# Relu rows spread by TensorE in more steps of a DLRM kernel, with the gathers' let-go, the loads' order and GpSimd's tiles set anew

## The chip, the cores and the metric

One core of one Trainium2 chip runs the whole kernel. The time is the device time of one execution in microseconds; the median of three runs stands for the kernel. TensorE is PE in the profile (PEld is its weight load), VectorE is DVE, ScalarE is ACT, GpSimd is POOL, SyncE is SP.

## The reference

512 samples with 32 fields each look up rows of 16 numbers in 32 tables (`tbl_f[ids[:, f]]`). Three layers of a compressed interaction network follow, then a small tower:

```python
x0 = xk = e                       # (512, 32, 16), gathered from 32 tables
for W in (W0, W1, W2):            # (32, 32, 64), (32, 64, 64), (32, 64, 64)
    xk = relu(einsum('bmd,bhd,mhk->bkd', x0, xk, W))
    outs.append(sum(xk, axis=2))  # 64 numbers a sample and layer
h = concatenate(outs + [dense_ctx], axis=1)      # (512, 208)
h = maximum(h @ W_top1 + b_top1, 0)              # (512, 512)
h = maximum(h @ W_top2 + b_top2, 0)              # (512, 256)
y = h @ W_top3                                   # (512, 1)
```

All in float32.

## The kernel before

**Blocks and steps.** The batch is cut into eight pairs of 64 samples. The first two pairs are cut once more, so there are ten blocks: 0 to 3 are narrow (512 columns of sample and dimension), 4 to 9 wide (1024 columns). A step is (layer, block); there are 30, in the order `BEGUN`. The two streams, even and odd pairs, have buffers of their own (`own`, `rotated`, `fields`, `hidden`).

**A step of layer 1 or 2.** The 64 relu rows of the layer before form two halves g of 32 rows. Each half, with every row repeated for four fields, is the one factor of eight products with the tiles of `fields`: 16 tiles of 128 rows in all. VectorE makes most of them, two or three to a product (`vz`, a ring of nine places); GpSimd makes the last `POOL_TILES[step]` of the second half (`pz`, a ring of four). TensorE contracts every tile with the weights into `acc` (L1025), `contract` adds one to `vz_used` or `pz_used` when a product's tiles are contracted. A step of layer 0 takes four tiles of `rotated` (or, in blocks 0 to 3, products with rows that TensorE turned, L969 and L992) and one product `oz` of GpSimd (L715, contracted at L1021). ScalarE takes the relu out of `acc` (L907); VectorE sums over the dimension (L841).

**How the relu rows reach the next layer.** VectorE reads its factor from PSUM (`factor`, a ring of three), GpSimd from SBUF (`hidden`). There are two ways. The *relay*: ScalarE issues two DMAs for each half, which write the rows four times into `hidden` (L918), and then copies `hidden` into `factor` (L876, "put"). The *spread*: TensorE multiplies the relu rows by a matrix of ones and zeros straight into `factor` (L955, `spread`). A step in `SPREAD` has both halves spread, four short matmuls on 32 rows each, and no relay; where GpSimd has tiles in it, ScalarE copies the second half from `factor` to `hidden` (L890). A step in `HALF` has the first half spread by two matmuls and the second relayed. Any other step has both halves relayed. A spread stands in TensorE's order behind the VectorE unit `spread_after(step, 0)`, which for a full one waits until both banks are free.

**The gathers.** GpSimd issues 128 indirect DMAs (L705), 16 for each pair, between its products: `GATHERS_IN[step][u]` says how many stand ahead of product u of a step. Each can be held further: `PACED[i]` is the count of `vz_used` for which gather i waits, `BEHIND_SPREAD[i]` a count of spreads (`factor_spread`). Both are waits in GpSimd's queue, so the products behind them wait too.

```python
if i in PACED:
    pool.wait_ge(vz_used, PACED[i])
if i in BEHIND_SPREAD:
    pool.wait_ge(factor_spread, BEHIND_SPREAD[i])
```

**The loads.** SyncE goes through `LOADS` in order: `scratch` writes gathered rows to DRAM when all 16 (or 8) have landed, `operands` loads `own`, `opposite` and the four `rotated` tiles of layer 0, `fields` loads the eight tiles of a block, each with the waits for the buffer's last readers.

After the last step the tower runs on TensorE, ScalarE and VectorE.

## Time and profile before

| what | us |
|---|---|
| median of 3 runs | 358.06 |
| lowest and highest | 357.75, 360.45 |
| profiled execution, its own time | 359.77 |
| its span, first to last instruction | 357.9 |
| PE, DVE, POOL, ACT busy | 312.5, 282.3, 246.4, 49.3 |

The profile is of one execution. Every time in a row counts from the start of its span. The records of matmuls carry a modelled end. A contraction of one tile is four records: two matmuls, each in two passes.

### The profile page before, as it was taken

Reading aid. Unit: us, or ns where it says so; the run is one execution under the profiler, and the core shown is the slowest. Engines: PE = TensorE matmul, PEld = TensorE weight load, DVE = VectorE, ACT = ScalarE, POOL = GpSimd, SP = SyncE. Lnnn points to the kernel's source line nnn. Section 1 sums busy time; section 2 is a strip of 40 time slices with the busy share of each in tenths; the row PEclk is TensorE's granted clock in tenths of the full one; section 3 lists DMA queues with packets and bytes.
Section 4 is the critical chain, followed back from the end, with each engine's and each line's share of the span. In section 5 each row is a group of like instructions: output and inputs, shape, how many; then the busy total and the mean of one; then the engine's idle time right before and its main releaser. Section 6 shows DMA issues by size and latency. Waiting matters only on the chain.

```text
span 357.9 us, 4669 instructions
## 1 busy us (share of the span) xinstructions
PE 312.5 (87%) x1798; PEld 128.4 (36%) x1798; DVE 282.3 (79%) x172; ACT 49.3 (14%) x70; POOL 246.4 (69%) x195
## 2 busy tenths in 40 slices
PE   0379777987878698998899999998999999999997
PEld 0345344543434235323233233332333333333334
DVE  0038496769589797999899899999999879999321
ACT  1010011011011111011022220121022111220011
POOL 5656556656657668859997997896997669719400
PEclk9996998999899899999999999999999999999999
DMA  6164744734976981959688979683599998050000
GB/s 198 45 215 138 216 114 108 215 69 119 311 220 174 325 306 28 316 190 332 205 289 282 289 232 314 196 281 64 175 321 363 304 287 201 33 133 0 2 0 0
DMA packets 34160, 68.09 MB, mean 190 GB/s; under 512 B 5722, under 2 KB 14938, under 8 KB 34138
## 3 DMA queue, kind: packets, MB, share of 16 engines
q1 hardware_dynamic: 23418, 56.77, 48.1%
q10 hardware_dynamic: 6624, 9.96, 9.4%
q0 software_dynamic: 4096, 1.06, 3.5%
q8 instruction: 14, 0.23, 0.3%
q14 instruction: 8, 0.07, 0.1%
HBM read 55.51 MB, written 2.03 MB: 161 GB/s over the span
## 4 chain that ended last, share of the span: by engine, by line
PE 58%; POOL 20%; issue 11%; DVE 7%; DMA 3%; ACT 0%; DVEq 0%; ACTq 0%; SPq 0%; POOLq 0%
PE acc L1025 48%; POOL gathered L705 12%; POOL pz L732 7%; DVE vz L791 6%; DMA hidden<-relu_out 2%; PE factor L955 2%; PE factor L1037 2%; PE factor L992 1%; PE acc L1021 1%; PE factor L1032 1%; PE factor L969 1%; PE factor L1044 1%; DMA gathered<-in_table,index 1%; POOL oz L715 1%; DVE vz L826 1%
## 5 line engine op out<-in xcount | busy, mean ns | idle before, releaser
L1025 PE MATMUL acc<-vz,w_sb 128*64 128x512 f32 (+1 forms) x1232 | 233.6, 517 | 20.4 <-DVE vz L791 9.8
L791 DVE TENSOR_TENSOR vz<-fields_sb,factor 128x1024 f32<-128x1024 f32 (+3 forms) x113 | 230.8, 2093 | 23.5 <-PE acc L1025 13.7
L705 POOL DMA_INDIRECT gathered<-in_table,index x128 | 121.9, 953 | 66.6 <-issue 28.3
L1025 PEld LDWEIGHTS acc<-vz,w_sb 128*64 128x64 f32 x1232 | 89.3, 143 | 148.4 <-issue 111.3
L732 POOL TENSOR_TENSOR pz<-fields_sb,hidden 128x1024 f32<-128x1024 f32 (+1 forms) x52 | 118.0, 2293 | 19.1 <-DMA hidden<-relu_out 10.0
L1025 PE MATMUL acc<-pz,w_sb 128*64 128x512 f32 (+1 forms) x208 | 51.0, 580 | 2.7 <-POOL pz L732 2.7
L907 ACT ACTIVATE relu_out<-acc 128x512 f32<-128x512 f32 (+1 forms) x30 | 15.4, 513 | 175.3 <-PE acc L1025 111.6
L876 ACT ACTIVATE factor<-hidden 128x1024 f32<-128x1024 f32 (+1 forms) x23 | 20.1, 879 | 65.0 <-DMA hidden<-relu_out 30.5
L791 DVE TENSOR_TENSOR vz<-rotated,factor 128x2048 f32<-128x2048 f32 x12 | 26.9, 2280 | 0.0
L1025 PEld LDWEIGHTS acc<-pz,w_sb 128*64 128x64 f32 x208 | 14.5, 137 | 32.8 <-issue 23.2
L841 DVE TENSOR_REDUCE feats<-relu_out 128x32 f32<-128x512 f32 (+1 forms) x30 | 17.2, 573 | 9.4 <-ACT relu_out L907 7.7
L992 PE MATMUL factor<-gathered,unit_sb 32*128 32x128 f32 x8 | 1.6, 492 | 15.0 <-DMA gathered<-in_table,index 15.0
L955 PE MATMUL factor<-relu_out,unit_sb 32*128 32x512 f32 (+1 forms) x68 | 11.0, 539 | 2.4 <-issue 1.9
L831 DVE TENSOR_TENSOR vz<-own,factor 128x1024 f32<-128x1024 f32 x4 | 4.7, 1218 | 7.3 <-PE acc L1025 7.3
L1021 PE MATMUL acc<-oz,w0c_sb 128*64 128x256 f32 (+1 forms) x72 | 8.7, 366 | 1.8 <-POOL oz L715 1.8
L808 DVE TENSOR_TENSOR vz<-own,factor 128x512 f32<-128x512 f32 x2 | 1.4, 683 | 10.0 <-PE factor L992 10.0
L876 ACT ACTIVATE factor<-own 128x1024 f32<-128x1024 f32 x6 | 6.2, 1026 | 11.1 <-issue 7.8
L1021 PEld LDWEIGHTS acc<-oz,w0c_sb 128*64 128x64 f32 x72 | 5.0, 147 | 7.2 <-POOL oz L715 3.5
L890 ACT ACTIVATE hidden<-factor 128x1024 f32<-128x1024 f32 (+1 forms) x4 | 3.7, 916 | 25.5 <-PE factor L955 13.8
L955 PEld LDWEIGHTS factor<-relu_out,unit_sb 32*128 32x128 f32 x68 | 3.7, 183 | 9.5 <-issue 8.7
L760 DVE TENSOR_TENSOR w_sb<-vz 128x256 f32<-128x256 f32 x1 | 0.4, 426 | 8.3 <-DMA w0c_sb<-in_w0c 8.3
L855 DVE TENSOR_SCALAR vz<-factor,bt_sb 128x512 f32<-128x512 f32 x2 | 1.5, 751 | 6.7 <-PE factor L1044 6.7
(37 smaller groups left out, 60.3 us busy)
## 6 DMA issues: line engine op xcount, KB each, us to landing
fields_sb<-fields SPq DMA_DIRECT2D x48, 512.0 KB
rotated<-fields SPq DMA_DIRECT2D x24, 512.0 KB
fields_sb<-fields SPq DMA_DIRECT2D x32, 256.0 KB
hidden<-relu_out ACTq DMA_DIRECT2D x30, 256.0 KB, 5.1
own<-fields SPq DMA_DIRECT2D x6, 512.0 KB
gathered<-in_table,index POOLq DMA_INDIRECT x128
hidden<-relu_out ACTq DMA_DIRECT2D x16, 128.0 KB
fields<-gathered SPq DMA_DIRECT2D x6, 256.0 KB, 3.9
```

Source lines behind the costliest of these rows:

```text
L705: nc.gpsimd.indirect_dma_start(gathered[:, pair % GRING, j, :], None, table, bass.IndirectOffsetOnAxis(ap=index[:, i:i + 1], axis=0)).then ...
L732: nc.gpsimd.tensor_tensor(pz[:, at % PRING, 0:cols], fields[s][:, t, col:col + cols], hidden_of(step, g), ALU.mult).then_inc(pz_ready, 1)
L791: nc.vector.tensor_tensor(vz[:, at:at + nt, 0:cols].rearrange("p t (a n) -> p t a n", n=half), src[:, t:t + nt, col:col + cols].rearrange( ...
L831: nc.vector.tensor_tensor(made.rearrange("p t (q x) -> p t q x", q=QUART), whole.rearrange("p (q x) -> p q x", q=QUART)[:, None, :, :] .br ...
L841: nc.vector.tensor_reduce(feats[layer][:, pair, first:first + count], relu_of(step).rearrange("p (b d) -> p b d", d=DIM), op=ALU.add, axis ...
L876: nc.scalar.activation(factor_of(step, g), src.rearrange("p (a n) -> p a n", a=2), ACT.Copy).then_inc(factor_put, 1)
L907: nc.scalar.activation(relu_of(step), acc[:, n % 2, 0:half], ACT.Relu).then_inc(relu_done, 1)
L955: last = nc.tensor.matmul(factor_of(step, g)[:, ab, :], unit_sb[row:row + HROWS, :], relu_of(before)[row:row + HROWS, :], start=True, stop ...
L992: last = nc.tensor.matmul(slot_of(step, held)[:, ab, wave * quarter:(wave + 1) * quarter], by, rows[row, :], start=True, stop=True)
L1021: last = nc.tensor.matmul(acc_of(step, q // 2)[:, part], w0c_sb[:, by_field(b), q, :], quarters, start=False, stop=q % 2 == 1)
L1025: last = nc.tensor.matmul(acc_of(step, ab), w_sb[layer][:, kt, :], z[:, ab * half:(ab + 1) * half], start=start and j == 0, stop=stop and ...
L1037: return nc.tensor.matmul(to, wt2_sb[:, k, m * P:(m + 1) * P], rows, start=k == 0, stop=k == F_TOP1 // P - 1)
```

## The change

`SPREAD` goes from five steps to ten: (2,1), relayed before, and (2,0), (2,2), (1,3), (1,7), half spread before. `HALF` goes from seven to five: (1,2), (2,4), (2,7) stay, (2,5) and (1,1) are new. `BEHIND_SPREAD` is emptied, so a gather waits for `vz_used` alone. The tables `POOL_TILES`, `GATHERS_IN`, `PACED` and `LOADS` are set anew; the order of the steps and all functions stay as they are. Two narrow tiles go from VectorE to GpSimd ((1,1) and (2,3)), so VectorE has 135 products instead of 137 and the numbers in `PACED` count in the new numbering. The reflow of `BEGUN`, whose content is the same, is left out.

```diff
@@ -71,31 +71,32 @@
 BURST = (1, 2, 3)
 
 
-SPREAD = [(1, 0), (2, 3), (1, 4), (1, 5), (1, 9)]
-
-
-HALF = [(2, 0), (1, 2), (2, 2), (1, 3), (2, 4), (1, 7), (2, 7)]
-
-
-POOL_TILES = {(1, 0): 0, (2, 0): 0, (1, 1): 1, (2, 1): 0, (1, 2): 0, (2, 2): 0, (1, 3): 0, (2, 3): 3, (1, 4): 1,
-    (1, 5): 5, (2, 4): 3, (2, 5): 4, (1, 6): 4, (1, 7): 3, (2, 6): 4, (2, 7): 5, (1, 8): 6, (1, 9): 4, (2, 8): 3,
-    (2, 9): 6}
+SPREAD = [(1, 0), (2, 3), (1, 4), (1, 5), (1, 9), (2, 1), (1, 7), (2, 2), (1, 3), (2, 0)]
+
+
+HALF = [(1, 2), (2, 4), (2, 7), (2, 5), (1, 1)]
+
+
+POOL_TILES = {(1, 0): 0, (2, 0): 0, (1, 1): 2, (2, 1): 0, (1, 2): 0, (2, 2): 0, (1, 3): 0, (2, 3): 4, (1, 4): 1, (1,
+    5): 5, (2, 4): 3, (2, 5): 3, (1, 6): 4, (1, 7): 3, (2, 6): 6, (2, 7): 5, (1, 8): 5, (1, 9): 4, (2, 8): 4, (2,
+    9): 5}
 
 FIRST_GATHERS = 21
-GATHERS_IN = {(0, 1): (2,), (0, 2): (11,), (1, 1): (1,), (0, 3): (7,), (0, 4): (24,), (0, 5): (15,), (2, 3): (2,
-    0, 1), (1, 4): (2,), (1, 5): (10, 0, 0, 2, 0), (2, 4): (3, 0, 0), (0, 6): (2,), (2, 5): (7, 0, 0, 0), (1, 6):
-    (0, 1, 0, 2), (1, 7): (3, 4, 0), (0, 8): (8,)}
-
-
-PACED = {12: 1, 13: 2, 14: 4, 17: 5, 18: 6, 19: 7, 20: 8, 22: 9, 24: 11, 25: 14, 26: 15, 28: 16, 29: 17, 30: 18,
-    31: 19, 33: 20, 36: 24, 37: 25, 38: 26, 39: 27, 40: 28, 43: 30, 44: 31, 45: 32, 46: 33, 47: 34, 48: 36, 49:
-    37, 51: 38, 53: 40, 54: 41, 56: 43, 57: 44, 59: 45, 60: 46, 61: 47, 62: 48, 63: 49, 64: 51, 67: 53, 68: 54,
-    69: 55, 70: 57, 71: 58, 73: 59, 74: 60, 75: 61, 78: 62, 79: 63, 82: 64, 85: 69, 87: 71, 88: 72, 91: 73, 93:
-    74, 97: 78, 99: 80, 102: 83, 104: 84, 106: 85, 107: 86, 109: 87, 112: 96, 114: 97, 117: 99, 119: 100, 121:
-    102, 122: 103, 125: 104, 126: 105, 127: 106}
-
-
-BEHIND_SPREAD = {10: 1, 11: 3, 15: 4, 24: 5, 26: 6, 36: 7, 43: 8, 45: 9, 55: 10, 61: 11, 80: 12, 85: 13, 93: 14}
+GATHERS_IN = {(0, 1): (5,), (0, 2): (12,), (1, 1): (0, 0), (0, 3): (6,), (0, 4): (23,), (0, 5): (15,), (2, 3): (0,
+    0, 2, 1), (1, 4): (2,), (1, 5): (9, 2, 0, 0, 0), (2, 4): (0, 4, 0), (0, 6): (1,), (2, 5): (7, 0, 0), (0, 7):
+    (0,), (1, 6): (1, 1, 0, 1), (1, 7): (5, 1, 2), (0, 8): (7,), (2, 6): (0, 0, 0, 0, 0, 0), (2, 7): (0, 0, 0, 0,
+    0), (0, 9): (0,), (1, 8): (0, 0, 0, 0, 0), (1, 9): (0, 0, 0, 0), (2, 8): (0, 0, 0, 0), (2, 9): (0, 0, 0, 0, 0)}
+
+
+PACED = {14: 1, 15: 2, 17: 3, 18: 4, 20: 5, 22: 6, 23: 7, 25: 8, 26: 11, 27: 13, 30: 14, 31: 16, 32: 17, 34: 18, 36:
+    19, 37: 20, 38: 23, 39: 24, 40: 25, 41: 26, 42: 27, 44: 28, 45: 29, 46: 30, 47: 32, 48: 33, 49: 34, 51: 35, 52:
+    36, 53: 37, 54: 38, 55: 39, 56: 40, 57: 41, 58: 42, 60: 44, 61: 45, 62: 46, 63: 47, 64: 48, 66: 49, 67: 50, 68:
+    52, 69: 53, 70: 54, 71: 55, 73: 56, 74: 57, 75: 58, 77: 59, 79: 60, 82: 63, 83: 64, 84: 66, 85: 67, 87: 69, 90:
+    70, 92: 71, 95: 72, 96: 74, 98: 77, 100: 78, 102: 80, 103: 81, 106: 82, 108: 83, 109: 84, 110: 87, 111: 89, 112:
+    92, 113: 93, 115: 94, 117: 95, 118: 96, 119: 97, 120: 98, 121: 99, 123: 100, 126: 101, 127: 102}
+
+
+BEHIND_SPREAD = {}
 
 AFTER_ROW = (8,)
 
@@ -114,11 +115,11 @@
 IN_FLIGHT = 3
 IN_FLIGHT_DIRECT = 3
 
-LOADS = [('scratch', 0), ('fields', 0), ('scratch', 1), ('operands', 1), ('fields', 1), ('scratch', 2),
-    ('operands', 2), ('scratch', 3), ('operands', 3), ('fields', 2), ('scratch', 4), ('operands', 4), ('fields',
-    3), ('scratch', 5), ('operands', 5), ('fields', 4), ('fields', 5), ('scratch', 6), ('operands', 6),
-    ('scratch', 7), ('operands', 7), ('fields', 6), ('fields', 7), ('scratch', 8), ('operands', 8), ('scratch',
-    9), ('operands', 9), ('fields', 8), ('fields', 9)]
+LOADS = [('scratch', 0), ('fields', 0), ('scratch', 1), ('operands', 1), ('fields', 1), ('scratch', 2), ('operands',
+    2), ('scratch', 3), ('operands', 3), ('fields', 2), ('scratch', 4), ('fields', 3), ('operands', 4), ('scratch',
+    5), ('operands', 5), ('fields', 4), ('fields', 5), ('scratch', 6), ('scratch', 7), ('operands', 7), ('operands',
+    6), ('fields', 6), ('fields', 7), ('scratch', 8), ('operands', 8), ('scratch', 9), ('operands', 9), ('fields',
+    8), ('fields', 9)]
 
 
 OWN, ACROSS = -1, L0TILES
```

## Rows read from the trace of the kernel before

**Rows 1.** Page, parts 1 and 4: engines' busy time, shares of the chain.

```profile
PE 312.5 (87%) x1798; PEld 128.4 (36%) x1798; DVE 282.3 (79%) x172; ACT 49.3 (14%) x70; POOL 246.4 (69%) x195
...
PE 58%; POOL 20%; issue 11%; DVE 7%; DMA 3%; ACT 0%; DVEq 0%; ACTq 0%; SPq 0%; POOLq 0%
```

**Rows 2.** Windows: length, busy (x) of PE, PEld, DVE, ACT, POOL; PEclk, DMA share, GB/s.

```profile
60.00:65.00 5.00, 5.00 (x38) 3.16 (x35) 5.00 (x5) 0.99 (x2) 2.53 (x3) 0.66 0.72 207
...
90.00:95.00 5.00, 4.38 (x24) 2.52 (x26) 2.89 (x2) 0.39 (x1) 2.84 (x3) 0.66 0.94 268
...
100.00:120.00 20.00, 15.42 (x120) 7.64 (x120) 17.33 (x15) 2.78 (x5) 12.63 (x14) 1.00 0.70 194
...
160.00:180.00 20.00, 17.34 (x79) 5.26 (x77) 18.31 (x8) 2.22 (x3) 18.65 (x12) 1.00 0.79 251
...
220.00:240.00 20.00, 20.00 (x96) 6.75 (x94) 20.00 (x10) 2.65 (x3) 17.64 (x14) 1.00 0.82 269
```

**Rows 3.** Chain in order of time: start us, us, what, instructions.

```profile
24.43 1.71 PE factor L955 x8
...
251.54 30.90 PE acc L1025 x144
```

**Rows 4.** Timeline of PE: start, us, what, count [idle before <-releaser].

```profile
134.25 1.08 PE L1021 MATMUL acc<-oz,w0c_sb 128*64 128x256 f32 x8 [0.43 <-POOL oz L715]
...
137.94 0.65 PE L1025 MATMUL acc<-pz,w_sb 128*64 128x256 f32 x4 [0.88 <-POOL pz L732]
...
162.16 2.79 PE L1025 MATMUL acc<-vz,w_sb 128*64 128x512 f32 x12 [1.42 <-DVE vz L791]
...
175.23 1.08 PE L1025 MATMUL acc<-pz,w_sb 128*64 128x512 f32 x4 [1.24 <-POOL pz L732]
...
250.46 1.08 PE L1021 MATMUL acc<-oz,w0c_sb 128*64 128x256 f32 x8 [1.34 <-POOL oz L715]
```

**Rows 5.** Timeline of POOL, gathers, the same columns.

```profile
131.23 0.95 POOL L705 DMA_INDIRECT gathered<-in_table,index  x1 [1.95 <-remote]
...
157.56 0.95 POOL L705 DMA_INDIRECT gathered<-in_table,index  x1 [2.57 <-PE acc L1025]
...
158.81 0.95 POOL L705 DMA_INDIRECT gathered<-in_table,index  x1 [0.30 <-issue]
...
248.71 0.94 POOL L705 DMA_INDIRECT gathered<-in_table,index  x1 [1.70 <-PE acc L1025]
```

**Rows 6.** Groups by form: busy us, mean ns of one | idle before.

```profile
L955 PEld LDWEIGHTS factor<-relu_out,unit_sb 32*128 32x128 f32 x68 | 3.7, 183 | 9.5 <-issue 8.7 <-ACT relu_out L907 0.8
...
L791 DVE TENSOR_TENSOR vz<-fields_sb,factor 128x1024 f32<-128x1024 f32 x43 | 50.1, 1215 | 9.6 <-PE acc L1025 4.8 <-PE factor L955 4.8
...
L732 POOL TENSOR_TENSOR pz<-fields_sb,hidden 128x1024 f32<-128x1024 f32 x48 | 112.9, 2377 | 19.1 <-DMA hidden<-relu_out 10.0 <-PE acc L1025 3.9 <-DMA fields_sb<-fields 2.9
```

**Rows 7.** Timeline of PE, four spreads: narrow half, narrow full, wide full, wide half.

```profile
75.24 0.70 PE L955 MATMUL factor<-relu_out,unit_sb 32*128 32x256 f32 x4
...
128.66 0.71 PE L955 MATMUL factor<-relu_out,unit_sb 32*128 32x256 f32 x8
...
153.32 1.14 PE L955 MATMUL factor<-relu_out,unit_sb 32*128 32x512 f32 x8
...
164.89 1.13 PE L955 MATMUL factor<-relu_out,unit_sb 32*128 32x512 f32 x4
```

**Rows 8.** Timeline of PE, the spread of (2,2).

```profile
90.62 0.70 PE L955 MATMUL factor<-relu_out,unit_sb 32*128 32x256 f32 x4 [1.88 <-issue]
```

**Rows 9.** Timeline of DVE, a unit of (2,1).

```profile
95.80 1.75 DVE L791 TENSOR_TENSOR vz<-fields_sb,factor 128x1536 f32<-128x1536 f32 x1 [2.73 <-PE acc L1025]
```

**Rows 10.** Timeline of SP: issues of scratch 7 and of its rotated tiles, fields 6.

```profile
167.70 0.59 SPq L577 DMA_DIRECT2D fields<-gathered  x1
...
174.57 5.76 SPq L618 DMA_DIRECT2D rotated<-fields  x4
...
187.93 30.23 SPq L639 DMA_DIRECT2D fields_sb<-fields  x16
```

**Rows 11.** Timeline of ACT: the relu of (1,5).

```profile
178.93 0.60 ACT L907 ACTIVATE relu_out<-acc 128x512 f32<-128x512 f32 x1 [9.80 <-issue]
```

More of the change, by code:

```diff
@@ L58, in turn @@
     return sum(1 for a in range(b) if stream(a) == stream(b))
-BEGUN = [(0, 0), (1, 0), (0, 1), (2, 0), (0, 2), (1, 1), (0, 3), (1, 2), (2, 1), (2, 2), (1, 3), (0, 4), (0, 5),
-    (2, 3), (1, 4), (1, 5), (2, 4), (0, 6), (2, 5), (0, 7), (1, 6), (1, 7), (0, 8), (2, 6), (2, 7), (0, 9), (1,
-    8), (1, 9), (2, 8), (2, 9)]
+BEGUN = [(0, 0), (1, 0), (0, 1), (2, 0), (0, 2), (1, 1), (0, 3), (1, 2), (2, 1), (2, 2), (1, 3), (0, 4), (0, 5), (2,
+    3), (1, 4), (1, 5), (2, 4), (0, 6), (2, 5), (0, 7), (1, 6), (1, 7), (0, 8), (2, 6), (2, 7), (0, 9), (1, 8), (1,
+    9), (2, 8), (2, 9)]
 INSIDE = {}
```

## The prediction

> **Names.** A step is (layer, block). V41 is the 41st product of VectorE in the kernel of before, and `vz_used` counts how many of these TensorE has contracted. A step is narrow on blocks 0 to 3 (512 columns) and wide on 4 to 9 (1024 columns). L955 is the spread: four short matmuls ("full") or two ("half"), each recorded as two instructions.
>
> **What bounds the kernel now.** I read the page's first part and the chain that ended last [rows 1]. TensorE is busy 312.5 of 357.9 us and carries 58% of the chain; GpSimd carries 20%, VectorE 7%. The windows of 20 us [rows 2] part the span: from 100 to 120 us TensorE is busy 15.4 and VectorE 17.3, so neither is full and they wait for each other; from 160 to 180 TensorE misses 2.7 us; from 220 to 240 both are full. The chain [rows 3] has a stretch of 144 contraction instructions, 30.90 us long, from 251.54 us on, and nearly nothing but TensorE behind it. So after 251 us only TensorE's own work counts; a gain must bring the earlier stages forward, and whatever is added to TensorE late is paid in full.
>
> The idle stretches of TensorE that another engine's lateness explains in the wide stage are five [rows 4]: 0.43 before the contraction of oz at 134.25 (released by GpSimd), 0.88 at 137.94 (GpSimd), 1.42 at 162.16 (VectorE), 1.24 at 175.23 (GpSimd), 1.34 at 250.46 (GpSimd, oz). Four of the five, 3.89 us, are GpSimd's. GpSimd itself stood still shortly before each [rows 5]: 1.95 us before the gather at 131.23, 2.57 before that at 157.56, 1.70 before that at 248.71, where two gathers that follow without a wait are 0.30 apart. By the code the first two are gathers 79 and 93, which wait for V63 and V74, with a spread's count behind 80 and on 93; the last is gather 127, which waits for V106.
>
> **The let-go of the gathers.** In the new table gather 79 waits for the last unit of (1,3) (old V61), 93 for nothing of its own (92 waits for the first unit of (1,4), old V72), and 127 for the third unit of (1,7) (old V103, three units earlier than V106). The spread counts go altogether. So the three stops shrink by up to 1.65, 2.27 and 1.40 us (each less the usual 0.30). Between the product of (1,4) and the last product of (1,5) GpSimd now makes 12 gathers; after, 11, since one more stands before. A gather costs 1.25 us (157.56 to 158.81) [rows 5]. The last product of (1,5) then comes 2.27 + 1.25 = 3.5 us earlier, more than the 1.24 for which TensorE waited; the 1.65 at 131 us likewise covers 0.43 + 0.88. At 249 us oz of (0,8) stands behind gather 127: without the stop of 1.40, and with 7 gathers instead of 8 in front, it is 2.65 earlier, against an idle of 1.34. All four close: **-3.89**. Ends: 0 if something else is as late, -3.9 if all close. I take the whole, since each supply moves by more than its gap. The gathers' earlier landing reaches nobody directly: no landing of gathered rows stands in the chain after the start.
>
> **Tiles between GpSimd and VectorE.** (1,1) gives GpSimd one narrow tile more and (2,3) another; a product of two narrow tiles takes VectorE 1.215 us [rows 6], so 0.61 each, 1.22 in all. In the narrow stage a place in the ring often decides instead, so I take **-0.6** (ends 0 and -1.2). Wide tiles only change step: 48 before and after. The one that can hurt is (2,6), with 6 on GpSimd instead of 4. Six take 6 x 2.377 = 14.3 us [rows 6]. TensorE needs the sixth after 8 tiles of VectorE and 5 of GpSimd; a tile is four instructions, and 144 in 30.90 us make 0.86 us a tile [rows 3], so after 11.2 us of contractions. It first contracts oz, 1.08 us [rows 4], so it wants the sixth 12.3 us after oz is there; GpSimd starts right behind oz, with a lead of 2.65 - 1.34 = 1.3 us. TensorE waits 14.3 - 12.3 - 1.3 = **+0.7** (ends 0 and 2.0, if GpSimd has no lead).
>
> **More spreads on TensorE.** Durations [rows 7]: narrow full 0.71, narrow half 0.70; wide full 1.14, wide half 1.13. Half and full cost nearly the same, because the four matmuls stand on different groups of rows. (2,0), (2,2), (1,3) and (1,7) go from half to full: 0.01 each. (1,1) gets a half, (2,1) a full: 0.70 + 0.71. (2,5) gets a half: 1.13. The wide part, 1.13 + 0.01, is added where TensorE is full: **+1.1**. The narrow 1.4 falls where TensorE misses 4.6 of 20 us [rows 2]: I take half, **+0.7**. Lower end of the narrow part 0; for the upper end, added instructions are 24 narrow (4+4+8+4+4) and 8 wide (4+4), and a weight load of this line takes 183 ns [rows 6]: 4.4 and 1.5 us if no load hides, 5.9 in place of 1.8, and the whole sum would be +1.2 (359.3).
> The Trainium skill ("TensorE: Matmul & The Clock Gate", Part 3, "The mechanism") has matmuls on different row groups run side by side, which agrees with 0.71 against 0.70; but it also says that a weight load overlaps a running matmul only where their row groups differ. A spread sits between contractions over all 128 rows, so by that rule its loads stay bare and the change comes out at that upper end; the durations don't show it, the finish of one spread does (the rival below).
> What goes on the other side: the relays of these halves. ScalarE no longer issues 16 relay DMAs nor makes eight copies into factor, and one copy into hidden is new, that of (1,7): the narrow full steps have no tile on GpSimd. In this trace no product of VectorE waits for such a copy in the narrow stage, so I count them at 0; the cover is the distance between copy and use, and (1,7)'s relay of two DMAs, which stands in the chain, is replaced by a spread behind the third unit of (1,6), about as late. The copy for GpSimd then stands behind that spread; five gathers instead of three run ahead of the product, which cover it. On ScalarE only the relu of (1,6) is queued behind the copy's wait, and that is due later.
>
> **The place of two spreads.** The spread of (2,2) stands behind V41 and waits for the relu of (1,2), which ended at V40: TensorE idles 1.88 us there, at 90.62 [rows 8]. In full it needs both banks and stands two units later, when that relu is long done. Gain between 0 and 1.88; VectorE's waits for a place follow (2.73 us at 95.80 [rows 9]). I take half, **-0.9**, as VectorE's own pace limits what TensorE can do with it.
>
> **Loads on SyncE.** operands of (0,6) move behind scratch and operands of block 7. Now scratch 7 goes at 167.70 and the last of its block's operands at 174.57 + 5.76 = 180.3 [rows 10]; it was held by SyncE's earlier work, not by gather 95 (two gathers behind 157.56, so at 160.1 [rows 5]). With the gathers 3.5 us earlier and scratch 7 at an estimated 159, its operands are out 12.6 us later and those of block 6, six issues, about 7 us after that: by some 179. (0,6) is wanted when (2,4) ends, at 187.93 [rows 10] less the gain, about 184.5. Cover about 5 us: 0. If it is gone, VectorE's (0,6) waits for its rotated tiles, and TensorE after it. fields 3 ahead of operands 4 puts (0,4)'s operands eight issues later, with no wait for them now: 0.
>
> **Sum.** -3.89 - 0.6 + 0.7 + 1.1 + 0.7 - 0.9 = -2.9. The profiled execution (359.77 us by its own time, 357.9 of it span) becomes about 356.9; it stands 1.7 above the median 358.06, which becomes **355.2**.
>
> **The rivals.** (a) *The early stage comes free.* Besides the 1.88, the granted clock fell in the stretch 90 to 95 us to a mean of 0.66 [rows 2], that is, to the 1.2 GHz level for part of it, and cost (1 - 0.66) x 5 = 1.7 us of work; TensorE had just idled. If the spread's later place takes both and VectorE's waits at 95.80, the stretch gives 1.88 + 1.7 + about 1 more instead of 0.9, and a like drop from 60 to 65 us [rows 2] one more 1.7: -2.9 - 3.7 - 1.7 = -8.3, about 349.8. For it: waits of VectorE for TensorE stand all through this stage. Against: the table moves only a few positions there.
> The Trainium skill (same page, "Why this matters for your kernels") holds that idle gaps of TensorE between bursts bring it back to the low clock; the 1.88 us of idle followed by 0.66 agrees with the direction.
> (b) *The gaps only move.* TensorE and VectorE are both full from 220 to 240 us [rows 2], so a lead of GpSimd is worth only what TensorE idles; if new waits (place in the ring, the six products of (2,6)) take it, 3.9 becomes 1 and the sum 0: 358.
> (c) *Slower: narrow spreads lie bare.* The full spread of (1,0) stands in the chain with 1.71 us from 24.43 [rows 3], where records of its kind say 0.71 [rows 7]. If each of the five narrow steps that get more pays 1.0 like that on the path and the bare loads cost 4.4, the added 9.4 in place of 0.7 makes -2.9 + 8.7 = +5.8: 363.9. It turns slower once the narrow stage pays over 3.6 us (0.7 + 2.9). For it: VectorE waits for TensorE's late counts there [rows 9]. Against: the spreads are issued a few units before they are needed.
> (d) That the change does not do what it says: the units' counts may come as late as the spreads' do, so that letting go by `vz_used` alone is no earlier; in (b).
>
> **Chances.** The forecast with its surroundings (352.5 to 357.5) 0.45, of which 0.18 lies under 354.5; (a) 0.22; (b) and (d) 0.15; (c) 0.18. Within 1% (3.6 us either way) is about what a measurement of this kernel can tell from no change. Faster by over 1%: 0.18 + 0.22 = 0.40; within: 0.27 + 0.15 = 0.42; slower: 0.18. The range takes (a) and the near half of (c): 349.5 to 361.5.
>
> **What the profile after would show.** Right: no stop of GpSimd over 1 us before gathers 79, 93, 127; idle of TensorE before oz of (0,8) and before the last pz of (1,5) gone; the end of (1,5) on TensorE at about 176 instead of the 178.9 at which its relu begins [rows 11]; the same length from there to the end, plus about 1.1; no idle of 1.9 us ahead of the spread of (2,2). Wrong: (1,3) ends on TensorE later than in the trace of before (rival c), or VectorE waits for rotated tiles of (0,6), or TensorE waits at the sixth product of (2,6) by more than 1 us.

## The result, and the profile after

The changed kernel takes 367.84 us (median of 10 runs, 363.33 to 369.78) against 358.5 (10 runs, 355.84 to 360.45) of the kernel before: ratio 1.0234, 95% interval 1.018 to 1.0288. It is 2.3% slower; 355.2 was forecast, and the time lies above the range. Its profiled execution took 366.12 us, 364.3 of it span, at a mean granted clock of 0.977. In this trace every line number is one higher (L1026 is the contraction, L792 VectorE's product, L706 the gather, L956 the spread, L908 the relu).

The page of the changed kernel, parts 1 and 4, against [rows 1]:

```profile
PE 317.0 (87%) x1830; PEld 129.2 (35%) x1830; DVE 281.3 (77%) x170; ACT 44.8 (12%) x63; POOL 248.8 (68%) x197
...
PE 74%; DVE 9%; issue 9%; another core or an unknown queue 2%; POOL 2%; DMA 1%; ACTq 1%; ACT 0%; DVEq 0%; SPq 0%
```

TensorE's work grew by 4.5 us, the span by 6.4. Its windows, with the columns of [rows 2]:

```profile
60.00:65.00 5.00, 3.21 (x18) 2.11 (x16) 0.33 (x1) 0.00 (x0) 2.73 (x4) 0.74 0.73 222
90.00:95.00 5.00, 4.11 (x32) 1.99 (x32) 4.03 (x4) 0.39 (x1) 2.76 (x4) 1.00 0.70 211
100.00:120.00 20.00, 16.59 (x136) 7.94 (x129) 17.43 (x16) 1.69 (x3) 13.08 (x14) 1.00 0.68 212
120.00:140.00 20.00, 14.24 (x78) 5.70 (x80) 13.79 (x9) 2.39 (x4) 13.15 (x14) 0.85 0.91 301
160.00:180.00 20.00, 17.54 (x83) 5.28 (x80) 18.93 (x9) 2.65 (x3) 15.04 (x11) 1.00 0.71 220
220.00:240.00 20.00, 19.89 (x100) 6.71 (x98) 20.00 (x9) 2.22 (x3) 15.68 (x11) 1.00 0.85 265
```

And from 120 to 140 us in the kernel before:

```profile
120.00:140.00 20.00, 17.49 (x112) 7.74 (x114) 19.21 (x15) 2.99 (x5) 14.67 (x16) 0.91 0.69 249
```

The late windows are about as full as before. The loss is early: from 120 to 140 us TensorE and VectorE each miss 6 us (2.5 and 0.8 in the kernel before), and from 60 to 65 VectorE does 0.33 us of work in five. The relus on ScalarE place it, those of (0,0), (2,0), (1,3), (0,5), (1,5) and (2,9) in the changed kernel:

```profile
29.38 0.38 ACT L908 ACTIVATE relu_out<-acc 128x256 f32<-128x256 f32 x1 [10.85 <-PE acc L1022]
...
65.64 0.38 ACT L908 ACTIVATE relu_out<-acc 128x256 f32<-128x256 f32 x1 [14.54 <-PE acc L1026]
...
134.09 0.38 ACT L908 ACTIVATE relu_out<-acc 128x256 f32<-128x256 f32 x1 [14.92 <-remote]
...
144.00 0.60 ACT L908 ACTIVATE relu_out<-acc 128x512 f32<-128x512 f32 x1 [5.15 <-PE acc L1026]
...
186.00 0.60 ACT L908 ACTIVATE relu_out<-acc 128x512 f32<-128x512 f32 x1 [6.58 <-PE acc L1026]
...
346.03 0.60 ACT L908 ACTIVATE relu_out<-acc 128x512 f32<-128x512 f32 x1 [13.13 <-PE acc L1026]
```

In the kernel before the same six begin at 23.99, 58.28, 124.36, 136.54, 178.93 [rows 11] and 339.65. So the changed kernel is 5.4 us late after its first step, 7.4, 9.7 and 7.5 in the narrow stage, then 7.1, and 6.4 at the end: in this profile all is lost before 135 us.

**The first loss.** TensorE (first two rows), VectorE and GpSimd of the changed kernel:

```profile
16.73 1.49 PE L993 MATMUL factor<-gathered,turned_sb 32*128 32x128 f32 x16
24.22 0.80 PE L993 MATMUL factor<-gathered,turned_sb 32*128 32x128 f32 x4 [6.00 <-remote]
...
21.08 1.22 DVE L813 TENSOR_TENSOR vz<-own,factor 128x1024 f32<-128x1024 f32 x1 [1.75 <-remote]
...
18.74 0.95 POOL L706 DMA_INDIRECT gathered<-in_table,index  x1 [0.30 <-issue]
20.00 0.95 POOL L706 DMA_INDIRECT gathered<-in_table,index  x1 [0.30 <-issue]
21.25 0.95 POOL L706 DMA_INDIRECT gathered<-in_table,index  x1 [0.30 <-issue]
27.08 0.95 POOL L706 DMA_INDIRECT gathered<-in_table,index  x1 [4.88 <-PE acc L1026]
```

In the kernel before TensorE runs through here, and gathers 10 and 11, which wait for two spreads' counts, pause:

```profile
16.90 2.42 PE L992 MATMUL factor<-gathered,turned_sb 32*128 32x128 f32 x20
...
18.32 0.95 POOL L705 DMA_INDIRECT gathered<-in_table,index  x1 [0.96 <-PE factor L992]
20.32 0.95 POOL L705 DMA_INDIRECT gathered<-in_table,index  x1 [1.05 <-PE factor L995]
```

The matmul at 24.22 waits for a count of TensorE's own earlier matmuls, the last of whose records ends at 18.22. It gets it six microseconds late, 2.97 us after the start of the last gather of an unbroken row. **The largest loss** has the same form. TensorE, ScalarE (above, 134.09) and GpSimd at the end of (1,3):

```profile
122.57 4.20 PE L1026 MATMUL acc<-vz,w_sb 128*64 128x256 f32 x31
127.97 1.94 PE L1026 MATMUL acc<-vz,w_sb 128*64 128x512 f32 x8 [1.20 <-issue]
...
134.53 1.23 PE L956 MATMUL factor<-relu_out,unit_sb 32*128 32x256 f32 x8 [2.51 <-issue]
...
131.06 0.94 POOL L706 DMA_INDIRECT gathered<-in_table,index  x1 [0.30 <-issue]
134.33 0.95 POOL L706 DMA_INDIRECT gathered<-in_table,index  x1 [2.32 <-remote]
```

The last contraction of (1,3) ends at 126.77 and that of (0,4) begins at 127.97, but the relu of (1,3) starts at 134.09, 3.03 us after the start of the last gather of another row. VectorE, GpSimd and TensorE's next spread stand meanwhile. At 126.77 the changed kernel is 2.4 us behind the relu of (1,3) in the kernel before (124.36), at 134.09 it is 9.7 us behind. The kernel before has the same form in small, at the idle of 1.88 us ahead of the spread of (2,2) [rows 8]. TensorE's last contractions and the relu in it:

```profile
85.68 3.06 PE L1025 MATMUL acc<-vz,w_sb 128*64 128x256 f32 x22
...
90.19 0.39 ACT L907 ACTIVATE relu_out<-acc 128x256 f32<-128x256 f32 x1 [7.63 <-PE acc L1025]
```

How many counts are late cannot be read as surely. Take for each of TensorE's counts the next record of that count in the trace: within 1.5 us after a gather's start it comes over 0.5 us behind the end of the matmul for 54 of 109 in the kernel before and for 52 of 107 in the changed one; more than 2.5 us after one, for 1 of 88 and 0 of 95, the usual delay being 0.02 us. But records of counts are missing where gathers run: the kernel before has 194 for 216 counts of TensorE. A missing record looks like a late count, so these shares are upper bounds. VectorE shows how far that goes. By the same measure 53 of 99 of its counts are late near a gather, with 90 records for 137 products; yet in all 27 waits of over 0.3 us that TensorE spends on a product of VectorE in the two kernels, it starts within 0.15 us of the product's end. What is sure is an engine that waits for a count of TensorE and starts microseconds after the matmul's end; those are read singly here.
The Trainium skill ("Perfetto Trace Analysis", "Tensor Engine Instruction (MATMUL, LD_WEIGHTS)") says that the end of a matmul in the profile is an estimate, and that the count goes out only when PSUM has acknowledged the write. The rows agree that the two can part, by 7.3 us at 126.77; by this page a delay lies between recorded end and count, where no row of TensorE shows it. That it is PSUM's acknowledgement that comes late, no run here shows.

**The late stage.** The products and oz that were expected to come free, TensorE and GpSimd of the changed kernel:

```profile
167.44 1.94 PE L1026 MATMUL acc<-vz,w_sb 128*64 128x512 f32 x8 [1.04 <-DVE vz L792]
170.79 2.79 PE L1026 MATMUL acc<-vz,w_sb 128*64 128x512 f32 x12 [1.42 <-DVE vz L792]
...
180.63 2.75 PE L1026 MATMUL acc<-pz,w_sb 128*64 128x512 f32 x12
...
256.74 1.08 PE L1022 MATMUL acc<-oz,w0c_sb 128*64 128x256 f32 x8
...
252.94 0.94 POOL L706 DMA_INDIRECT gathered<-in_table,index  x1 [0.30 <-issue]
253.90 0.75 POOL L716 TENSOR_TENSOR oz<-gathered,opposite 128x256 f32<-128x256 f32 x1
```

The idles of 1.24 and 1.34 us [rows 4] are gone, as are GpSimd's stops at gathers 93 and 127 [rows 5]. The stop at gather 79 is not: it is 2.32 (134.33) in place of 1.95, as the count it waits for is itself late. An idle of 1.04 us of TensorE behind VectorE (167.44) is new.

### The profile page after: what moved, and what is told of

The parts are those of the page before. It is cut to its first block, busy times and chain, and to the rows that moved or that the text cites. A ratio compares the mean times of both kernels' runs of the same rounds, so it can differ in the third digit from the quotient of the medians.

```text
span 364.3 us, 4692 instructions
## 1 busy us (share of the span) xinstructions
PE 317.0 (87%) x1830; PEld 129.2 (35%) x1830; DVE 281.3 (77%) x170; ACT 44.8 (12%) x63; POOL 248.8 (68%) x197
## 4 chain that ended last, share of the span: by engine, by line
PE 74%; DVE 9%; issue 9%; another core or an unknown queue 2%; POOL 2%; DMA 1%; ACTq 1%; ACT 0%; DVEq 0%; SPq 0%
PE acc L1026 60%; DVE vz L792 9%; PE factor L956 3%; PE acc L1022 2%; PE factor L970 2%; POOL gathered L706 2%; PE factor L1038 2%; PE factor L993 1%; PE factor L1033 1%; ACTq L919 1%; PE factor L1045 1%; DMA gathered<-in_table,index 1%; DMA first_sb<-in_first_row 0%; PE acc L1038 0%
## 5 line engine op out<-in xcount | busy, mean ns | idle before, releaser
L1026 PE MATMUL acc<-vz,w_sb 128*64 128x512 f32 (+1 forms) x1224 | 231.7, 512 | 18.2 <-DVE vz L792 8.3
L792 DVE TENSOR_TENSOR vz<-fields_sb,factor 128x1024 f32<-128x1024 f32 (+3 forms) x111 | 229.5, 2118 | 23.3 <-PE acc L1026 9.8
L706 POOL DMA_INDIRECT gathered<-in_table,index x128 | 122.0, 953 | 63.9 <-issue 27.7
L1026 PEld LDWEIGHTS acc<-vz,w_sb 128*64 128x64 f32 x1224 | 86.6, 140 | 148.3 <-issue 115.7
L733 POOL TENSOR_TENSOR pz<-fields_sb,hidden 128x1024 f32<-128x1024 f32 (+1 forms) x54 | 120.4, 2258 | 22.5 <-DMA hidden<-relu_out 7.1
L1026 PE MATMUL acc<-pz,w_sb 128*64 128x512 f32 (+1 forms) x216 | 51.6, 571 | 0.0
L908 ACT ACTIVATE relu_out<-acc 128x512 f32<-128x512 f32 (+1 forms) x30 | 15.4, 513 | 186.6 <-PE acc L1026 129.4
L792 DVE TENSOR_TENSOR vz<-rotated,factor 128x2048 f32<-128x2048 f32 x12 | 27.0, 2281 | 5.5 <-issue 5.5
L1026 PEld LDWEIGHTS acc<-pz,w_sb 128*64 128x64 f32 x216 | 15.2, 137 | 29.5 <-issue 25.7
L877 ACT ACTIVATE factor<-hidden 128x1024 f32<-128x1024 f32 (+1 forms) x15 | 14.6, 971 | 54.8 <-DMA hidden<-relu_out 27.8
L956 PE MATMUL factor<-relu_out,unit_sb 32*128 32x256 f32 (+1 forms) x100 | 15.0, 562 | 3.0 <-issue 3.0
L970 PE MATMUL factor<-gathered,turned_sb 32*128 32x128 f32 x96 | 7.3, 309 | 2.7 <-issue 2.7
L956 PEld LDWEIGHTS factor<-relu_out,unit_sb 32*128 32x128 f32 x100 | 5.2, 202 | 12.4 <-issue 12.4
L891 ACT ACTIVATE hidden<-factor 128x1024 f32<-128x1024 f32 (+1 forms) x5 | 4.7, 938 | 37.3 <-PE factor L956 23.2
L993 PE MATMUL factor<-gathered,turned_sb 32*128 32x128 f32 x32 | 3.6, 436 | 6.0 <-remote 6.0
L970 PEld LDWEIGHTS factor<-gathered,turned_sb 32*128 32x128 f32 x96 | 5.0, 188 | 6.4 <-issue 6.4
```

Of the source, the lines that this page charges most:

```text
L706: nc.gpsimd.indirect_dma_start(gathered[:, pair % GRING, j, :], None, table, bass.IndirectOffsetOnAxis(ap=index[:, i:i + 1], axis=0)).then ...
L733: nc.gpsimd.tensor_tensor(pz[:, at % PRING, 0:cols], fields[s][:, t, col:col + cols], hidden_of(step, g), ALU.mult).then_inc(pz_ready, 1)
L792: nc.vector.tensor_tensor(vz[:, at:at + nt, 0:cols].rearrange("p t (a n) -> p t a n", n=half), src[:, t:t + nt, col:col + cols].rearrange( ...
L877: nc.scalar.activation(factor_of(step, g), src.rearrange("p (a n) -> p a n", a=2), ACT.Copy).then_inc(factor_put, 1)
L908: nc.scalar.activation(relu_of(step), acc[:, n % 2, 0:half], ACT.Relu).then_inc(relu_done, 1)
L956: last = nc.tensor.matmul(factor_of(step, g)[:, ab, :], unit_sb[row:row + HROWS, :], relu_of(before)[row:row + HROWS, :], start=True, stop ...
```

## The experiments

**Theory G** has two parts: TensorE's counts reach the waiting engines late while GpSimd issues gathers; the old places kept the gathers off the counts that mattered. **Rival S**: the added spreads cost TensorE (the bare loads of rival c). **L**: the order of loads. Other letters, and the numbered forms of G, are explained in the expectations that use them. Ratios are to the kernel before on the same chip, with 95% intervals; 1% is 3.6 us.

**1. Which part of the change.** Three kernels: the let-go alone, the spreads alone, and all but the spreads.

```
e1_letgo_only (before):   BEHIND_SPREAD = {}
e3_spreads_only (before): SPREAD, HALF as changed; BEHIND_SPREAD to the same spreads
e4_tables_only (changed): SPREAD, HALF of before
```

> The kernel before with BEHIND_SPREAD emptied and nothing else changed. Theory G (a count that TensorE adds reaches the other engines late while gathers are issued, in the trace of after about 2 to 3 us after the start of the last gather issued; the spread waits kept gathers out of the way of the spreads' counts): TensorE stops between 18 and 24 us as in after, and the whole is 4 to 9 us slower than before. Theory S (the added spreads' weight loads lie bare in the narrow stage): no change, within 1.5 us, or up to 3 us faster, as in my prediction. Theory L (the other tables, GATHERS_IN, PACED, LOADS): no change.

Measured: 362.03 us, 1.0103 (1.0019 to 1.0187).

> The kernel before with SPREAD and HALF of after; every gather that waited for a spread waits for the same one under its new number, all other tables as in before. Theory S: most of the loss is here, 4 to 8 us slower than before. Theory G: the spreads themselves cost about the 1 to 2 us of TensorE that their records show, but the new spreads' counts are unprotected, so 0 to 4 us slower. Theory L: 0 to 1.

Measured: 360.56 us, 1.0037 (0.9986 to 1.0088).

> The kernel after with SPREAD and HALF of before, so let-go by vz_used alone and all the new tables stay. Theory G: at least as slow as the let-go alone, 4 to 9 us over before. Theory S: the loss goes, within 2 us of before. Theory L: 5 to 9 us over before, but then the let-go alone shows nothing.

Measured: 369.56 us, 1.0287 (1.0187 to 1.0388). The spreads lose nothing that can be measured, with or without the new tables; rival S falls. The loss sits in the tables, and the let-go alone makes 1%, 3.7 us, less than the 4 to 9 that theory G gave it.

**2. Is it the gathers?** One kernel drops all pacing; one moves the gathers off GpSimd; one keeps them there as plain DMAs; the last makes those as long as gathers. The last three leave the lookup out: they fetch rows of fixed places in the table, not those that the ids name, so they measure what the gathers cost and are no replacement for them.

```
e5_no_pacing (before):     PACED = {}; BEHIND_SPREAD = {}
e6_no_gathers (before):    sp.dma_start(gathered.., table[rows])    for indirect_dma_start, on SyncE
e12_plain_from_pool:       nc.gpsimd.dma_start(gathered.., table[i * P:(i + 1) * P, :])   in its place
e15_plain_as_long (e12):   + nc.gpsimd.tensor_tensor(waste, spare, spare, ALU.mult)  after each
```

> The kernel before with both PACED and BEHIND_SPREAD emptied: GpSimd issues each gather as soon as its queue comes to it. Theory G (counts of TensorE reach the others late while gathers are issued back to back): the long runs of gathers in the narrow stage, 24 and 15 in a row, hold TensorE's counts for many us each; 15 to 40 us slower than before. Theory P (my prediction's: GpSimd's stops cost, its gathers cost nothing to others): 3 to 6 us faster than before. Theory L (the load order and tile tables): no change.

Measured: 414.99 us, 1.154 (1.1437 to 1.1644). TensorE, ScalarE and GpSimd in it (the contraction that ends at 36.97, the relu of (0,0) that waits for it, the last of the gathers in between):

```profile
35.90 1.07 PE L1016 MATMUL acc<-vz,w0c_sb 128*64 128x128 f32 x8
54.41 1.23 PE L950 MATMUL factor<-relu_out,unit_sb 32*128 32x256 f32 x8 [17.44 <-ACT relu_out L902]
...
53.97 0.38 ACT L902 ACTIVATE relu_out<-acc 128x256 f32<-128x256 f32 x1 [35.32 <-remote]
...
47.01 0.94 POOL L700 DMA_INDIRECT gathered<-in_table,index  x1 [0.30 <-issue]
```

With gathers back to back a count comes 17.0 us late, and 7.0 us after the start of the last of them, so the 3 us of the changed kernel are no fixed time. The kernel loses 54 us, where 15 to 40 were expected.

> The kernel before with no indirect DMA at all: in place of the 128 gathers on GpSimd, SyncE issues as many plain DMAs of 128 rows of 64 bytes from fixed places of the table, so the looked-up rows are other ones than ids names. Theory G: TensorE's counts arrive on time, the idle before VectorE's products in the narrow stage (about 20 us from 30 to 125) mostly goes, and the granted clock no longer falls; 10 to 30 us faster than before. Theory P: GpSimd's 122 us of gathers go, which frees its products in the wide stage, but the narrow stage keeps its length; 3 to 8 us faster, all of it after 125 us.

Measured: 351.12 us, 0.9751 (0.9659 to 0.9843), though SyncE's loads are now late (GpSimd waits 84.8 us in all for `opposite`).

> The kernel before with each of its 128 gathers replaced, at its place on GpSimd and with all its waits, by a plain DMA of 128 rows in a row of the table (other rows than the ids name, so the output is not the reference's). Theory G1 (what holds up TensorE's counts is the gather's indirect form, the reading of 128 indices and descriptors made for them): counts of TensorE come without the 2 to 3 us, 350 to 354, ratio 0.975 to 0.985. Theory G2 (any DMA that GpSimd issues itself does it, since its descriptors are made by the engine and written out): counts late as before, 356 to 362, ratio 0.995 to 1.005.

Measured: 333.64 us, 0.933 (0.9248 to 0.9412), a gain more than twice that of theory G1.

> The kernel with plain DMAs in place of the gathers (other rows than the ids name, so the output is not the reference's), each followed on GpSimd by a product of 128x256 that nobody reads, which takes about 0.74 us, so that GpSimd is as long at each as at a gather. Theory G1 (most of the gain of plain DMAs is that TensorE's counts come in time): 333 to 341, ratio 0.93 to 0.955. Rival P (most of it is GpSimd's time): 348 to 358, ratio 0.975 to 1.00.

Measured: 333.91 us, 0.9221 (0.9156 to 0.9287). In the first fence two groups of its page (busy, mean ns of one), in the second TensorE at the start, without the stall, in the third two windows, in the last the same windows of the kernel before:

```profile
L708 POOL DMA_DIRECT2D gathered<-in_table x128 | 73.9, 577 | 12.4 <-PE acc L1034 5.4
...
L716 POOL TENSOR_TENSOR waste<-spare 128x256 f32<-128x256 f32 x128 | 80.1, 626 | 2.9
```

```profile
16.24 2.41 PE L1001 MATMUL factor<-gathered,turned_sb 32*128 32x128 f32 x20
```

```profile
20.00:60.00 40.00, 36.07 (x331) 19.97 (x330) 31.45 (x32) 3.62 (x8) 36.24 (x64) 0.96 0.66 189
...
100.00:140.00 40.00, 37.30 (x232) 15.48 (x232) 39.77 (x24) 5.65 (x9) 37.63 (x57) 1.00 0.86 275
```

```profile
20.00:60.00 40.00, 30.58 (x257) 16.64 (x258) 25.04 (x26) 2.63 (x6) 24.77 (x28) 0.91 0.53 152
...
100.00:140.00 40.00, 32.91 (x232) 15.38 (x234) 36.54 (x29) 5.77 (x10) 27.30 (x29) 0.96 0.70 221
```

GpSimd is as long at each plain DMA and its filler (1.20 us) as at a gather (1.25), yet TensorE does 5.5 us more between 20 and 60 us and 4.4 between 100 and 140, and the gain is that of the kernel without the filler. In all three kernels without indirect gathers none of 216 counts is 0.5 us late. So it is the indirect form that holds TensorE's counts, not GpSimd's time and not its queue. The first part of theory G is shown, and with it that the kernel before still pays over 20 us for the gathers; the granted clock, 0.995 in these two profiles against 0.976, is part of that. What of the indirect form does it is open: the plain DMAs differ in reading no indices and also in fetching rows that lie side by side, and no run parts the two.

**3. Which places.** Two drop or restore the first holds, the next two add holds.

```
e11_first_two_free (before): BEHIND_SPREAD without 10: 1, 11: 3
e2_after_first (changed):    PACED 12: 1, 13: 2, 14: 4 and BEHIND_SPREAD = {10: 1, 11: 3}
e7_spreads_held (e3):        BEHIND_SPREAD + 34: 8, 49: 11
e8_after_held (e2):          BEHIND_SPREAD + 18: 4, 26: 5, 31: 6, 38: 8, ... 96: 16 (one for each spread)
```

> The kernel before, with only the first two of the thirteen spread counts dropped (gathers 10 and 11). Theory G, in which the stall of the start is all handed on: the first relu 2 to 5 us later and the end 2 to 3 us later, ratio 1.005 to 1.01. Rival (the start's loss is won back, as the ring fills up): the relus from (1,3) on within 1 us of before's, ratio 1.00.

Measured: 361.56 us, 1.0122 (1.0037 to 1.0208). TensorE in it, to be read beside the two starts above:

```profile
21.15 0.80 PE L992 MATMUL factor<-gathered,turned_sb 32*128 32x128 f32 x4 [2.86 <-remote]
```

Four gathers in a row from 15.05 cost 2.86 us; the changed kernel has six and pays 6.00.

> The kernel after, with gathers 10 to 14 held as in before (spreads 1 and 3, V1, V2, V4). Theory G: TensorE's stop of 6.0 us at 18.2 is gone, its first contraction starts at about 20 instead of 25.7, and the whole is 3 to 6 us faster than after, so within 5 us of before. Theories S and L: the stop at 18 us is something else's, or goes without a gain in total; the whole stays at 8 to 10 us over before.

Measured: 365.1 us, 1.0143 (1.0046 to 1.0239).

> Spreads only (the kernel before with SPREAD and HALF of after), and the two new spreads of (1,1) and (2,1) kept free of gathers as well: gather 34 waits for the one, 49 for the other. Theory G: as fast as before or 1 to 3 us faster, and faster than spreads only. Theory S (added spreads cost TensorE): still 1 to 2 us slower than before.

Measured: 358.84 us, 0.9981 (0.9928 to 1.0034).

> The kernel after with a spread wait given back to the gathers at each spread: 10 and 11 as in before, then one gather behind each later spread up to that of (1,5), all other tables as in after. Theory G: most of the loss goes, within 3 us of before. If the loss is in the other tables' places of the gathers against TensorE's units, only some 3 us of the 8 go, as in the run that gave back the first two alone.

Measured: 366.72 us, 1.0209 (1.0112 to 1.0306). Restoring the first holds removes the stall of the start (the first contraction begins at 19.97, as before) and perhaps 1% of time; more holds in the new table add nothing, where theory G had the kernel within 3 us of before: it is 7.5 us slower.

**4. Places against tiles and loads.** The old places in the changed kernel, whole and by halves; the new places in the wide stage with the old tiles; and each of the rest alone on kernel e7.

```
e9_after_places_before (changed):  PACED, GATHERS_IN, BEHIND_SPREAD of e7
e13_narrow_before_wide_after:      the same up to gather 81, as changed from 82 on (no spread counts from 80 on)
e14_narrow_after_wide_before:      the other way round
e16_wide_places_tiles_before (e7): PACED, GATHERS_IN from gather 82 on as changed, no spread counts from 80 on
e10_held_loads_after (e7):         LOADS as changed
e17_narrow_tiles (e7):             POOL_TILES (1, 1): 2, (2, 3): 4
e18_wide_tiles (e7):               POOL_TILES (2, 5): 3, (2, 6): 6, (1, 8): 5, (2, 8): 4, (2, 9): 5
```

> The changed kernel (its spreads, its tiles on GpSimd, its order of loads), with the gathers back in the places of the kernel before: VectorE's counts of before (one lower from the second unit count of (1,1) on, which has one unit less), the gathers inside the steps of before, and the spreads' counts of before with two more holds (gathers 34 and 49). Theory G (the places of the gathers against TensorE's counts are all of the loss): 355 to 361, ratio 0.99 to 1.005, relu of (1,3) within 2 us of before's. Theory L (the order of loads or the tiles between GpSimd and VectorE carry the second half of the loss): 363 to 366, ratio 1.012 to 1.02.

Measured: 363.15 us, 1.0192 (1.0072 to 1.0311). Theory G in its strong form, that the places are all of the loss, fails; but the interval is wide and takes in the changed kernel as well.

> The changed kernel with the old places for gathers 21 to 81 (VectorE's counts, steps and spread counts of before with two more holds), and the new places, without any spread count, for gathers 82 to 127. Theory G (the new table loses in its narrow half by late counts of TensorE, and its wide half does what the prediction said): relu of (1,3) 3 us before that of the kernel before, the end 5 to 7 us before it, 351 to 355 in the profile, ratio 0.98 to 0.99. Rival T (the tiles and spreads given away lose in the wide stage whatever the places): the end no earlier than before's, ratio 1.00 to 1.02.

Measured: 362.66 us, 1.0117 (1.0078 to 1.0157). Theory G had a gain; rival T's range holds.

> The changed kernel the other way round: its own places for gathers 21 to 81, the old places and spread counts for 82 to 127. Theory G: relu of (1,3) 8 to 11 us late as in the changed kernel, and 3 to 5 us more lost in the wide stage, 368 to 374, ratio 1.025 to 1.045. Rival T: as the changed kernel, ratio 1.02 to 1.025.

Measured: 370.21 us, 1.0227 (1.0137 to 1.0317).

> The kernel before with the spreads of the change and two more holds, its own tiles on GpSimd, its own places up to gather 81, and the new places without spread counts from 82 on. If the wide gain is the let-go's alone (the prediction's term of 3.9): end 4 to 8 us before that of the kernel before, ratio 0.98 to 0.99, the idles of TensorE before the last product of (1,5) and before oz of (0,8) gone. If it needs the new split of tiles: as the kernel with the two holds, ratio 0.995 to 1.005.

Measured: 362.58 us, 1.0021 (0.9975 to 1.0068). TensorE in it, at what was the idle of 1.42 us [rows 4], at the last product of (1,5) and at oz of (0,8):

```profile
167.69 2.79 PE L1018 MATMUL acc<-vz,w_sb 128*64 128x512 f32 x12 [2.67 <-DVE vz L784]
...
177.53 2.96 PE L1018 MATMUL acc<-pz,w_sb 128*64 128x512 f32 x12
...
253.63 1.08 PE L1014 MATMUL acc<-oz,w0c_sb 128*64 128x256 f32 x8
```

The idles of 1.24 and 1.34 us are gone, as the expectation had it, and yet there is no gain: TensorE now stands 2.67 us for VectorE instead.

> The kernel before with the spreads of the change and two more holds (358.84 in an earlier run), and now with the order of loads of the change, nothing else. Theory L: 362 or more, VectorE waits for rotated tiles of (0,6) or (0,4). Theory G: no change against that kernel, 357 to 360, ratio 0.995 to 1.003.

Measured: 359.37 us, 1.0023 (0.9978 to 1.0067). Theory L falls.

> The kernel before with the spreads of the change and two more holds, and the two narrow tiles that the change gives to GpSimd: (1,1) 2 in place of 1, (2,3) 4 in place of 3. The prediction's term for them is a gain of 0.6: ratio 0.99 to 1.00. Theory N (GpSimd, with a gather of 1.25 us each in the same stage, is what these tiles load, and TensorE's counts wait on it): 1 to 4 us slower than with the holds alone, ratio 1.002 to 1.01.

Measured: 363.34 us, 1.0027 (0.9978 to 1.0076).

> The kernel before with the spreads of the change and two more holds, and only the wide steps' new split: (2,5) 3 in place of 4, (2,6) 6 in place of 4, (1,8) 5 for 6, (2,8) 4 for 3, (2,9) 5 for 6. The prediction's term is 0.7 slower, with ends of 0 and 2.0: ratio 1.00 to 1.005, (2,6) ends 1 to 5 us late and (2,7) wins half of it back. Theory N': all of the tiles' loss lies here: ratio 1.008 to 1.015.

Measured: 362.56 us, 1.0069 (1.0029 to 1.011). TensorE at the fifth and sixth product of (2,6) in it:

```profile
262.81 1.08 PE L1021 MATMUL acc<-pz,w_sb 128*64 128x512 f32 x4 [0.26 <-POOL pz L728]
265.11 1.08 PE L1021 MATMUL acc<-pz,w_sb 128*64 128x512 f32 x4 [1.22 <-POOL pz L728]
```

What follows: e13 differs from the changed kernel in its narrow places and holds alone and lies at 1.0117 against 1.0234, with intervals apart: the narrow places lose 1.2%, 4.2 us. The wide places win nothing that can be measured (e16 against e7: 1.0021 against 0.9981, intervals overlapping). The wide tiles lose 0.7% against the kernel before (against e7 the intervals just touch). The narrow tiles are unclear. 0.3% and 0.7% for the tiles and 1.2% for the narrow places make 2.2% of the 2.3%; with such intervals that the sum comes out is in part luck. The hybrid e13, meant to beat both kernels, does not: none of the kernels with true gathers is faster than the kernel before by more than its interval.

One profile says little here. e9 and e13 hold the same places up to gather 79, and yet their relus of (1,3) start at 121.22 and 127.44: which counts fall behind a gather differs from one execution to the next, as it seems, and single runs of the kernel before lie between 355.44 and 366.88 us. From the relu of (0,5) to the last takes 202.0 us in the profile of the changed kernel and 203.1 in that of the kernel before, but 204.5 to 207.8 in the profiles of e8, e9, e13, e14 and e18, which have the same spreads and wide tiles (e4, with the tiles but the old spreads, takes 202.1): that the changed kernel lost nothing late is likely the luck of its one profile. The sizes above therefore come from ratios, the mechanism from rows.

## Why the prediction was wrong, step by step

- **The let-go of the gathers (-3.89): the step that failed.** It counted what GpSimd and TensorE would no longer wait for, and held the gathers' new places to cost nothing, as "the gathers' earlier landing reaches nobody directly". The landing does not, but the issue does. Two of the four idles closed, those at 134.25 and 137.94 [rows 4] gave way to one of 2.5 us before 134.53, and the new wide places alone brought nothing although both of the later idles closed there too (e16); the let-go alone lost 1% (e1), two dropped holds lost 1.2% (e11), and the changed narrow places together 4.2 us (e13). In place of -3.9 stands about +4. Nor was it a reason to take the whole that "each supply moves by more than its gap": in e16 the gaps close, and TensorE stands elsewhere. The argument had looked at three gathers late in the kernel; the first loss came from gathers 10 to 13, which it had not costed at all.
- **Tiles (-0.6 and +0.7).** Narrow: -0.6 was taken, e17 against e7 gives +0.5% (1.7 us) with overlapping intervals, so a gain is unlikely and a loss not shown. Wide: e18 against e7 is +0.9%, 3.2 us, over the end of 2.0 (the intervals just touch), with 1.22 us of it at the very product that was named. In the changed kernel itself that wait is missing, because oz (253.90) came early against TensorE (256.74): the lead of GpSimd was 2.1 us and not the 1.3 that I took.
- **Spreads (+1.1 and +0.7).** Not told from nothing: +0.4% for the spreads alone (e3), -0.2% with two more holds (e7). Rival (c) gave +5.8 by bare loads, and the page's rule on row groups ("TensorE: Matmul & The Clock Gate", Part 3, of the Trainium skill) stood behind it; e3, whose interval ends at +0.9% (3.2 us), leaves no room for 5.8. Its sign came true by another cause. The row it rested on, 1.71 us at 24.43 [rows 3] for a spread of 0.71, was the clue: two gathers begin at 23.09 and 24.34, and what came a microsecond late was the count. I had the symptom on the page and put the wrong name to it.
- **The place of two spreads (-0.9).** The idle of 1.88 us before the spread of (2,2) [rows 8] is gone. Most of it was a late count too: the contractions end at 88.74 and the relu that the spread waits for starts 1.45 us later, which the term put down to the spread's place. TensorE's 4.11 of 5 from 90 to 95 us came at a granted clock of 1.00 instead of 0.66 [rows 2]. That the narrow stage still lost 7 us shows how little one idle weighs where late counts make others. The clock fell elsewhere: 0.74 from 60 to 65, and 0.85 from 120 to 140 against 0.91 in the kernel before, in the stretch with the idle at (1,3).
- **Loads (0).** e10 shows nothing, as forecast.
- **Rivals.** (a) could not come, as the early stage got worse; (b) is what e16 shows, gaps that close and nothing won; in the changed kernel's own profile the relu of (1,5) to the last is 160.0 us against 160.7, where 1.1 more was forecast. (d) was half right: the counts waited for by number are as late as the spreads'.
- **What would show it.** That (1,3) ends later than before was named as a sign of rival (c); its last contraction ends over 2 us later and its relu starts 9.7 us later, and that is a sign of late counts. The other two, a wait for rotated tiles of (0,6) and one over 1 us at the sixth product of (2,6), do not show in the changed kernel. Of the signs of being right, the idles before oz of (0,8) and the last pz of (1,5) are gone, but the stop at gather 79 stayed, and the relu of (1,5) begins at 186.00 and not at about 176.

## What to carry over

Beside a stream of indirect gathers, compare when an engine's counts arrive with when its matmuls end; a releaser named "remote", or a relu that starts microseconds after its last contraction, can be a late count and not slow work. Look at an engine that waits, as a record that is missing looks the same. A wait that keeps a gather away from the next count that somebody needs can be worth more than the microsecond or two for which GpSimd stands still (two of them 1.2% in e11), though more of them brought nothing (e7, e8); drop or add such waits one at a time, each timed. Where the places of rows are known ahead, so that plain DMAs can fetch them, try that first: here the indirect form cost 27 us, while all of the retiming moved 9.

## What the runs showed of the hardware

- A count of TensorE comes 0.02 us after the matmul's recorded end when no indirect gather has started for 2.5 us (1 of 88 over 0.5 us). Behind gathers at 1.25 us pitch engines that waited got it 6.0 and 7.3 us late in the changed kernel (24.22 and 134.09, 2.97 and 3.03 us after the start of the last gather), and 17.0 us late in the kernel without pacing (7.0 us after the last). Why is open: no row shows where the count lies meanwhile.
- TensorE got VectorE's counts within 0.15 us in its 27 waits for them in the two kernels, gathers or not.
- While gathers run, the trace lacks records of counts: 194 for 216 of TensorE and 90 for 137 of VectorE's products in the kernel before, none missing in the kernels without indirect gathers.
- Plain DMAs of as many rows of 64 bytes from the same engine, 0.58 us each, rows side by side, do not do this: 0 of 216 counts late, 333.64 us in place of 360.93.
- With plain DMAs time of GpSimd is free in this kernel: 80.1 us more work on it left the ratio to the kernel before at 0.922 (0.933 without it).
